# Layer 2 of a graph kernel in 31 lots of 1 to 4 quads, late quads on GpSimd, range steps against a group constant

### Which function is being tuned?

```python
# x: (100000, 32), 50000 edges (src, dst), dst sorted and skewed to low nodes
h = jnp.maximum(_layernorm(x, axis=-1), 0.0)
# layer 1: message = sum of Clebsch-Gordan products of h[src] with edge attributes, mixed by W
x = x + _L0_gnn_ref(h, edge_index, edge_weight1, edge_attr_3, edge_attr_5, L0_gnn_W)   # segment_sum over dst
h = jnp.maximum(_layernorm(x, axis=-1), 0.0)
# layer 2
m = jax.nn.relu(h[src] + edge_attr_32)
x = x + (1.0 + eps[0]) * h + segment_sum(m, dst)
```

### What was edited?

Layer 2 gets 31 lots, small ones at both ends; the last three carry no dense work. The last quad of layer 1 and the last three of layer 2 are spread by one GpSimd instruction each. A range step compares the staged row number, less a constant of the group, with an iota over four windows, so its subtraction goes; a window that begins at a tile's start now points to an added blank record with an impossible row number. The adds left over before the range steps are ordered anew, and layer 1's transpose is issued behind the merge.

```diff
-LOT_QUADS = (4, 3)
-LOTS = 2 * PIECES
+LOT_QUADS = (1, 2, 3) + (4, 3) * 12 + (3, 2, 2, 1)
+LOTS = len(LOT_QUADS)
+LOT_FIRST = tuple(sum(LOT_QUADS[:n]) for n in range(LOTS + 1))
+LATE = {1: QUADS - 1, 2: QUADS - 3}
...
+            def spread_late(layer):
+                for q in range(LATE[layer], QUADS):
+                    t0 = q * QUAD
+                    if layer == 1:
+                        pool.wait_ge(s["msg_ready"], 2 * (q + 1))
+                        pool.wait_ge(s["meta_step"], 6 * PIECES)
+                    else:
+                        pool.wait_ge(e["done"], lot_of(q) + 1)
+                    pool.wait_ge(merged[layer], q - TURNS + 1)
+                    nc.gpsimd.tensor_tensor(spots[:, q % TURNS, :, :, :],
+                                            rows(t0, QUAD).unsqueeze(2).to_broadcast([P, QUAD, BLOCKS, FEAT]),
+                                            recs[:, t0:t0 + QUAD, FEAT + 1:REC].unsqueeze(3)
+                                            .to_broadcast([P, QUAD, BLOCKS, FEAT]), ALU.mult)\
+                        .then_inc(late_spots[layer], 1)
...
-                    wait(act, s["related"], k - TURNS + 1)
-                    wait(act, spots_ready[layer], QUADS + g - TURNS + 1)
+                    if g >= TURNS:
+                        act.wait_ge(hot_done[layer], QUADS + g - TURNS + 1)
+                    if g >= TURNS:
+                        act.wait_ge(late_spots[layer], QUADS - LATE[layer] + g - TURNS + 1)
...
             for q in range(QUADS):
-                spread_messages(1, q)
+                if q < LATE[1]:
+                    spread_messages(1, q)
...
-                    if u < len(quads):
+                    if u < len(quads) and quads[u] < LATE[2]:
                         spread_messages(2, quads[u])
...
-            def relate(layer, g):
-                k = (layer - 1) * ENDS + g
-                dve.wait_ge(s["staged"], k + 1)
-                if g >= TURNS:
-                    dve.wait_ge(hot_done[layer], QUADS + g - TURNS + 1)
-                nc.vector.tensor_tensor(rel[:, g % TURNS, :].unsqueeze(2), stage[:, g % TURNS, :, FEAT:FEAT + 1],
-                                        begin_ps[:, g * QUAD:(g + 1) * QUAD].unsqueeze(2), ALU.subtract)\
-                    .then_inc(s["related"], 1)
             def begin_hots(layer, g):
                 q = QUADS + g
-                if g + 1 < ENDS:
-                    relate(layer, g + 1)
+                dve.wait_ge(s["staged"], (layer - 1) * ENDS + g + 1)
                 wait(dve, merged[layer], q - TURNS + 1)
-                dve.wait_ge(s["related"], (layer - 1) * ENDS + g + 1)
-                nc.vector.tensor_tensor(oh[:, q % TURNS, :, :], iota_ps.unsqueeze(1).to_broadcast([P, QUAD, P]),
-                                        rel[:, g % TURNS, :].unsqueeze(2).to_broadcast([P, QUAD, P]), ALU.is_equal)\
-                    .then_inc(hot_done[layer], 1)
+                nc.vector.scalar_tensor_tensor(out=oh[:, q % TURNS, :, :],
+                                               in0=stage[:, g % TURNS, :, FEAT:FEAT + 1].to_broadcast([P, QUAD, P]),
+                                               scalar=-float(g * QUAD * P),
+                                               in1=iota_ps.rearrange("p (j n) -> p j n", n=P),
+                                               op0=ALU.add, op1=ALU.is_equal).then_inc(hot_done[layer], 1)
...
-            def ends(layer, last):
-                relate(layer, 0)
-                for g in range(TURNS):
-                    q = QUADS - TURNS + g
-                    if q >= last:
-                        first = first_cols(q)
-                        for j in range(QUAD):
-                            add(layer, q, j, first)
-                    begin_hots(layer, g)
+            def ends(layer, left):
+                for q in range(left, QUADS - 2):
+                    first = first_cols(q)
+                    for j in range(QUAD):
+                        add(layer, q, j, first)
+                first = first_cols(QUADS - 2)
+                add(layer, QUADS - 2, 0, first)
+                begin_hots(layer, 0)
+                add(layer, QUADS - 2, 1, first)
+                begin_hots(layer, 1)
+                add(layer, QUADS - 2, 2, first)
+                add(layer, QUADS - 2, 3, first)
+                first = first_cols(QUADS - 1)
+                add(layer, QUADS - 1, 0, first)
+                begin_hots(layer, 2)
+                for j in range(1, QUAD):
+                    add(layer, QUADS - 1, j, first)
...
-                norm = n < LOTS
+                norm, dense = n < LOTS, n < GROUPS
...
             for q in range(QUADS):
-                if q + 2 < QUADS:
-                    transpose(q + 2)
                 if q + 1 < QUADS:
                     expand(q + 1)
                 if q >= 1:
                     merge(1, q - 1)
+                if q + 2 < QUADS:
+                    transpose(q + 2)
```

More of the change, by code:

```diff
@@ L61 @@
 X_WINS = STORED // X_PIECES
-LOT_QUADS = (4, 3)
-LOTS = 2 * PIECES
+LOT_QUADS = (1, 2, 3) + (4, 3) * 12 + (3, 2, 2, 1)
+LOTS = len(LOT_QUADS)
+LOT_FIRST = tuple(sum(LOT_QUADS[:n]) for n in range(LOTS + 1))
+LOT_TILES = max(LOT_QUADS) * QUAD
+LATE = {1: QUADS - 1, 2: QUADS - 3}
 COMBOS = [(0, 0, 0), (0, 1, 1), (1, 0, 1), (1, 1, 0), (1, 1, 1), (2, 1, 1)]
@@ L137 @@
 W_BLOCKS = [(0, 3), (1, 1), (2, 4), (5, 5)]
-W_BLOCKS = [(0, 3), (1, 1), (2, 4), (5, 5)]
 def build(nc, x, dst, payload, cg, w_rows, eps, k16_in, ident_in, k32_in, rows_out, h_out, x1, out):
@@ L171, in build @@
         pay = at("pay", B, [P, TILES * ROW], i32)
-        recs = at("recs", B, [P, TILES, REC])
-        BX = B + TILES * REC * 4
+        recs = at("recs", B, [P, TILES + 1, REC])
+        BX = B + (TILES + 1) * REC * 4 // 32 * 32 + 32
         hT = at("hT", BX, [P, 2, P])
@@ L176, in build @@
         h_rows = at("h_rows", BX + 5632, [P, PIECE * FEAT])
-        square = at("square", BX, [P, LOT_QUADS[0] * QUAD, FEAT])
+        square = at("square", BX, [P, LOT_TILES, FEAT])
         d2_sq = at("d2_sq", BX + 2048, [P, GROWS, FEAT])
@@ L181, in build @@
         d2_rstd = at("d2_rstd", BX + 5888, [P, GROWS])
-        e_var = at("e_var", BX + 6016, [P, LOT_QUADS[0] * QUAD])
-        e_std = at("e_std", BX + 6080, [P, LOT_QUADS[0] * QUAD])
-        e_rstd = at("e_rstd", BX + 6144, [P, LOT_QUADS[0] * QUAD])
+        e_var = at("e_var", BX + 6016, [P, LOT_TILES])
+        e_std = at("e_std", BX + 6080, [P, LOT_TILES])
+        e_rstd = at("e_rstd", BX + 6144, [P, LOT_TILES])
         BT = B + TILES * ROW * 4
@@ L201, in build @@
         ones_row = at("ones_row", BT + 6528, [P, BINS])
-        feat_i = at("feat_i", BT, [P, 2, LOT_QUADS[0] * QUAD * FEAT], i32)
+        feat_i = at("feat_i", BT, [P, 2, LOT_TILES * FEAT], i32)
         dx1 = at("dx1", BT + 4096, [P, GROWS, FEAT])
@@ L212, in build @@
         begin_tile = at("begin_tile", C + 4864, [P, BINS], i32)
-        begin_part = at("begin_part", C + 5696, [P, BINS])
+        begin_i = at("begin_i", C + 5696, [P, BINS], i32)
         part_in = at("part_in", C + 8096, [P, TILES])
@@ L243, in build @@
         stage = at("stage", D + 16000, [P, TURNS, QUAD, REC])
-        rel = at("rel", D + 17792, [P, TURNS, QUAD])
         iota_b = k16[:, 0:BINS]
@@ L259, in build @@
         cen = y[1][:, 0, :].rearrange("p (t f) -> p t f", f=FEAT)
-        iota_ps = y[1][:, 1, 0:P]
-        begin_ps = y[1][:, 1, 192:192 + BINS]
+        iota_ps = hT_ps[:, 0:QUAD * P]
         d2_sum, e_sum = (y[1][:, 1, P + 32 * n:P + 32 * (n + 1)] for n in range(2))
@@ L268, in build @@
                  "hT_ready", "hT_copied", "y_ready", "y_used", "msg_ready",
-                 "x1_stored", "out_stored", "mix_ready", "consts_step", "numbers", "staged", "related"]
+                 "x1_stored", "out_stored", "mix_ready", "consts_step", "numbers", "staged", "blank"]
         s = {n: sem(n) for n in names}
@@ L275, in build @@
         spots_ready = {layer: sem(f"l{layer}_spots_ready") for layer in (1, 2)}
+        late_spots = {layer: sem(f"l{layer}_late_spots") for layer in (1, 2)}
         added = {layer: sem(f"l{layer}_added") for layer in (1, 2)}
@@ L299, in lot_quads, with lot_of, gathered_by @@
         def lot_quads(n):
-            first = n // 2 * PIECE_QUADS + n % 2 * LOT_QUADS[0]
-            return range(first, first + LOT_QUADS[n % 2])
+            return range(LOT_FIRST[n], LOT_FIRST[n + 1])
+        def lot_of(q):
+            return sum(first <= q for first in LOT_FIRST) - 1
+        def gathered_by(n):
+            return 16 * QUAD * sum(LOT_QUADS[n % 2:n + 1:2])
         def lot_tiles(n):
@@ L372, in _ @@
             for n in range(LOTS):
-                wait(sp, dn[2]["centred"], n - 1)
-                sp.dma_start(dx[n % 2][:, :, :].rearrange("p (w c) f -> p w (c f)", c=BLOCKS),
-                             by_window(x1)[:, n * GROUP:(n + 1) * GROUP, :]).then_inc(dx_in[n % 2], 16)
```

(94 more changed lines are left out.)

### Where does the old version spend its time?

How to read it: one execution, slowest core, us unless ns; L and a number is a source line. 1 busy time by engine, 2 the same in 40 slices (tenths; PEclk the granted TensorE clock), 3 DMA queues, 4 the chain that set the end, 5 groups by cost and what they waited for, 6 DMA issues and landing times.

```text
span 1727.0 us, 22085 instructions
## 1 busy us (share of the span) xinstructions
PE 904.2 (52%) x4470; PEld 610.2 (35%) x4470; DVE 1306.6 (76%) x3636; ACT 853.6 (49%) x3824; POOL 1232.1 (71%) x1278
## 2 busy tenths in 40 slices
PE   4665666664001676665666668703434344343477
PEld 2222222221000444443444446603333333333366
DVE  7998999996002887887888888836777877787788
ACT  0000000100002776776776775318878787877863
POOL 3777777777776777777777775677777777777456
PEclk9555555555555656767665758955555555555589
DMA  8931211121002111111112002722222222222037
GB/s 251 278 104 38 57 53 50 49 53 47 16 17 24 18 18 18 21 17 18 18 20 29 14 14 70 223 59 56 50 56 49 60 50 46 56 51 57 12 87 214
DMA packets 268806, 105.18 MB, mean 61 GB/s; under 512 B 121856, under 2 KB 266880, under 8 KB 268672
## 3 DMA queue, kind: packets, MB, share of 16 engines
q1 hardware_dynamic: 205504, 69.38, 16.8%
q0 software_dynamic: 37632, 21.55, 7.0%
q10 hardware_dynamic: 25536, 12.85, 2.7%
HBM read 56.53 MB, written 47.17 MB: 60 GB/s over the span
## 4 chain that ended last, share of the span: by engine, by line
POOL 58%; issue 25%; DVE 9%; PE 4%; DMA 2%; ACT 1%; ACTq 0%; DVEq 0%; POOLq 0%; SPq 0%
POOL h_rows L407 22%; POOL recs L430 19%; POOL sorted_rows L390 17%; PE acc L1042 2%; DVE junk L585 2%; DVE hot L580 1%; DVE table L735 1%; PE acc L1012 1%; DMA meta_i<-sorted_rows 1%; ACT stage L485 1%; DVE table L827 1%; DVE rel L809 1%; DVE y L618 0%; DVE acc L612 0%; PE acc L1017 0%
## 5 line engine op out<-in xcount | busy, mean ns | idle before, releaser
L471 ACT ACTIVATE spots<-recs 128x32 f32<-128x32 f32 x3136 | 680.7, 308 | 141.8 <-DVE recs L775 139.0
L1042 PE MATMUL acc<-spots,oh 128*128 128x128 f32 x2352 | 495.4, 377 | 356.2 <-issue 280.0
L1042 PEld LDWEIGHTS acc<-spots,oh 128*128 128x128 f32 x2352 | 427.8, 273 | 461.8 <-issue 426.2
L390 POOL DMA_INDIRECT sorted_rows<-pay,rows_i x392 | 377.0, 962 | 152.9 <-issue 126.3
L407 POOL DMA_INDIRECT h_rows<-h,meta_i x392 | 380.9, 972 | 123.7 <-issue 118.9
L430 POOL DMA_INDIRECT recs<-x,src_c x392 | 370.8, 946 | 135.8 <-issue 124.4
L735 DVE TENSOR_TENSOR table<-table,acc 128x128 f32 x784 | 218.7, 279 | 77.6 <-PE acc L1042 64.9
L768 DVE TENSOR_TENSOR prod<-y,meta_i 128x576 f32<-128x576 f32 x196 | 147.7, 754 | 96.3 <-PE y L1059 95.8
L1012 PE MATMUL acc<-hot,k 128*128 128x208 f16 x390 | 138.3, 355 | 131.7 <-DVE hot L580 129.9
L1051 PE MATMUL hT_ps<-ident,h_rows 128*128 128x128 f32 x98 | 41.6, 424 | 304.5 <-DMA h_rows<-h,meta_i 304.5
L585 DVE SCALAR_TENSOR_TENSOR junk<-k,bin_f,acc 128x208 f16<-128x208 f16 x392 | 166.0, 424 | 22.6 <-PE acc L1017 18.8
(11 more groups left out here) (87 smaller groups left out, 1078.2 us busy)
## 6 DMA issues: line engine op xcount, KB each, us to landing
h<-h_new ACTq DMA_DIRECT2D x28, 448.0 KB, 3.0
dx<-x SPq DMA_DIRECT2D x28, 448.0 KB
table<-in_x SPq DMA_DIRECT2D x13, 896.0 KB, 6.4
x<-table SPq DMA_DIRECT2D x6, 1792.0 KB, 7.8
out<-table SPq DMA_DIRECT2D x6, 1792.0 KB, 8.0
pay<-in_payload SPq DMA_DIRECT2D x14, 602.0 KB
sorted_rows<-pay,rows_i POOLq DMA_INDIRECT x392
h_rows<-h,meta_i POOLq DMA_INDIRECT x392, 2.4
```

The source lines that it names most:

```text
L390: pool.indirect_dma_start(rows_out, bass.IndirectOffsetOnAxis(rows_i[:, t:t + 1], 0), pay[:, t * ROW:(t + 1) * ROW], None).then_inc(s["sor ...
L471: last = nc.scalar.activation(spots[:, q % TURNS, j, c, :], recs[:, t, 0:FEAT], ACT.Copy, scale=recs[:, t, FEAT + 1 + c:FEAT + 2 + c])
L1042: last = nc.tensor.matmul(acc[q % TURNS][:, j, :], oh[:, q % TURNS, j, :], spots[:, q % TURNS, j, :, :].rearrange("p c f -> p (c f)"), sta ...
```

### How fast was the old version?

| what | value |
|---|---|
| median of three runs | 1723.85 us |
| the profiled execution | 1728.8 us, span 1727.0 us |
| busy: VectorE, GpSimd, PE, ScalarE | 1306.6, 1232.1, 904.2, 853.6 us |
| chain that ended last | GpSimd 58%, issue 25%, VectorE 9%, PE 4% |
| layer 1 gathers (L407), layer 2 gathers (L430) | 392 each, 972 and 946 ns busy each |
| ScalarE spread (L471) | 3136 instructions, mean 308 ns |
| GpSimd product of a range step (L417) | 98, mean 1056 ns |
| 1660 to 1700 us (range steps of layer 2) | VectorE busy 40.00 of 40 us, PE clock 1.00 |
| 1200 to 1580 us (lots of layer 2) | PE clock 0.50 |

### What was expected?

GpSimd's gathers, one per 1.25 us, were taken to set the pace in both layers, leaving gains behind the last gathers and in the range steps: 6.4 + 3.5 + 2 + 3.5 = 15.4 us, so 1708.5 us, between 1699 and 1715.

### Did it help?

New time over old: 0.987, so faster.

The changed kernel takes 1702.99 us (1702.2 to 1704.64), the kernel before 1724.66 us beside it: ratio 0.987, 95% interval 0.9853 to 0.9886. That is 21.7 us less, where 15.4 us were forecast.

A forecast was written before the change was run, and what follows sets the result against it.

The forecast's parts named there:

- Range steps: The steps after each layer's gathers: pace 1.20 us instead of 1.265 us without the subtraction, 49 x 2 x 0.065 = 6.4 us less.
- The transpose behind the merge: End of layer 1: one quad is already through when the last gather lands, 3.5 us less.
- Layer 1's last spread on GpSimd and adds that fill VectorE's wait: End of layer 1: one GpSimd product of 1.06 us instead of 3.5 us, and adds in the wait, bring 2 us.
- The end of layer 2: Behind layer 2's last gathers: GpSimd spreads three quads, short lots add norm chains, staging near 1647.7; 3.5 us less.
- the lot with two spreads: Near layer 2's end: a short lot forecast to take about 9.8 us, followed by the last one at 7 us.
- The early small lots: Start of the lots: they only fill idle time and give nothing at the end, since gathers stay the limit.
- The risk named in the forecast: Range steps: TensorE's clock stays at 0.5, eight matmuls take 2.05 us instead of 1.13, giving 1733 us; slower: chance 0.03.

### Why was the prediction right in direction and range, and too small?

The kernel became 21.7 us faster (1724.66 to 1702.99 us), with the same number of gathers. The main cause is less work behind layer 2's last gather: the last lots are small and carry no dense work, and GpSimd spreads the last three quads in 1.06 us each where ScalarE takes 3.5 us. From the last gather to the first range step's add it is 31.04 us in place of 40.02 us. Putting the lots of 4 and 3 quads back alone cost 3.7 us of that, giving the last three quads back to ScalarE alone cost 3.8 us, and a 4-column subtraction in each range step cost 0.8 us in this stretch. The subtraction gone from the 98 range steps is worth 6.8 us, this 0.8 us among them, and the transpose behind the merge 3.2 us.

- Range steps, forecast 6.4 us by a step of 1.20 us in place of 1.265 us, since VectorE is never idle there: right. The step is 1.195 us, and one more small VectorE instruction in each step brought 1.27 us and 6.8 us back. TensorE, with eight matmuls in 1.13 us, and the GpSimd product of 1.056 us stayed below the pace. The Trainium skill, page "SBUF — State Buffer", section "SBUF: two separate sides", says that a VectorE instruction with two SBUF inputs and a GpSimd instruction that reads SBUF lock each other out of a shared port pair. The new comparison takes its numbers from PSUM and only the staged record from SBUF, and the trace shows no such block: comparison 0.68 us and product 1056 ns, as before; the same numbers held in SBUF were not tried.
- The transpose behind the merge, forecast 3.5 us because one quad of messages is then done when the last gather lands: right. The stretch from the last transpose to the end of the last contraction fell from 9.15 to 5.54 us, and with the old order alone it was 8.70 us again, at a higher granted clock (0.61 in the stretch against 0.50).
- Layer 1's last spread on GpSimd and adds that fill VectorE's wait, forecast 2 us: the size is near (2.5 us), the cause only half right. VectorE's wait did go, but neither the spread nor the order of the adds was needed for that: with the spread back on ScalarE the stretch from the last contraction to the first range add stayed at 8.26 us, and with the old order of the adds it was 8.36 us (10.74 us before). What is left is the 1.82 us for which VectorE stood in front of the first subtraction, which needed staged records and stood ahead of ready adds; it went with the subtraction. The subtractions' own work in this stretch is 0.28 us. The wait also needed staging that began late, behind ScalarE's last spread. With ScalarE's spread back and staging late again, the missing subtraction alone kept the wait away; whether the earlier staging would be enough by itself was not run.
- The end of layer 2, forecast 3.5 us, measured 9.0 us: this term was mis-sized, and it holds nearly all of the error. The forecast had staging begin 28.4 us behind the last gather (1647.7 less 1619.30 us), and it begins after 23.78 us. The lot with two spreads was put at 9.8 us and the last one at 7 us, as norm chains that follow one another; the relus that end the lots are 7.54 and 5.22 us apart. In the first of these lots the chain does not show: VectorE's sum for the lot starts at 1613.96 us, before the relu of the lot ahead of it (1615.61), ScalarE's square follows that relu at 1615.92 with no wait, and ScalarE is busy through the lot; for the last lot of the kernel before it waited 2.80 us at that place. In the last one it does: ScalarE waits 0.51 and 3.84 us for VectorE. That the missing dense work lets VectorE run ahead fits this, but no run put dense work back alone. The forecast also charged about 1 us for one more quad of adds behind the staging. From staging to the first range add it is 7.26 us, before 7.12 us, for before VectorE stood 2.99 us in front of the first subtraction, 1.8 us of it with adds ready. The shorter lots (4.0 us) and the adds (0.9 us) are about 5 of the 5.5 us missed.
- The early small lots, forecast to give nothing at the end because gathers stay the limit: right behind the last gather. With small lots at the front and two lots of 4 quads at the end the stretch behind the last gather was 36.16 us, and with 4 and 3 quads throughout 34.72 us. The row of gathers itself was not the same, though, and the forecast did not have that: three of layer 2's gathers start about 1.7 us late in the two kernels without small lots at the front, and only two in the six kernels with them.
- The risk named in the forecast, that TensorE's granted clock stays at 0.5 (1.2 GHz) through the range steps and makes the kernel slower, did not come: in the changed kernel it is 0.52 from 1600 to 1629 us and 1.00 (2.4 GHz) from 1629 on, where eight matmuls take 1.13 us. Before, it was 0.63 in the 7 us in which the range steps begin.

The parts undone one at a time give 3.2 + 3.7 + 3.8 + 6.8 = 17.5 us of the 20.5 us outside the gathers; that they add up is an assumption, as no run undid two of them. The wait in front of the first subtraction accounts for about 2 us more in layer 1, by the trace and not by a run that puts it back; how lots, spreads and that wait share the last microsecond of layer 2 was not separated.

### What carries over to other kernels?

In a pipeline bound by a long row of gathers, look at what stands behind the last one: count the work that is left there, lot by lot, and shrink the last lots. In a steady loop whose engine is never idle, each small instruction that goes gives back what it adds to the step (0.07 us in each of 98 steps here, for a record 0.15 us long). Look also at which instruction stands first in an in-order queue when a new stage begins: one tiny subtraction waiting for its data held up adds that were ready.

### What did the runs show of the hardware that was not expected?

In layer 2 GpSimd's gathers come every 1.25 us, but about every 142 us, 112 gathers apart, one starts 1.6 to 1.8 us late, with nothing that the profile names before it. Timeline of the kernel before, then of the changed one:

```profile
1268.13 0.94 POOL L430 DMA_INDIRECT recs<-x,src_c  x1 [1.98 <-issue]
```

```profile
1391.19 0.95 POOL L453 DMA_INDIRECT recs<-x,src_c  x1 [1.91 <-issue]
```

Layer 2 has three such gaps in the kernel before and in the one with lots of 4 and 3 quads (494.20 and 493.20 us from first to last gather), ahead of gathers 113, 225 and 337, counted from 0. The changed kernel and all that begin with its small lots have two (491.4 to 492.2 us), ahead of gathers 221 and 333; 112 gathers before the first of these, at 109, there is none. So about 1.7 us of the gain came with a gap that went, and it went with the small lots at the front; why the early gap is missing no run shows. The Trainium skill, page "Runtime: NRT & Kernel Launch", section "Instruction fetch mechanics", says that an engine's instructions are streamed in blocks and that the cost of a block's end is mostly hidden; no run here shows whether these gaps are such block ends.

Layer 1's 392 gathers took 496.3 to 500.0 us from first to last in the changed kernel and its six variants, whose gather code there is the same, at a mean of 964 to 974 ns each: a spread of 3.7 us that no edit made. The kernel before lies inside it (499.16 us), so the 2.90 us of this row in the table are no gain of the change.
